# Another order for the first three pipeline steps of a fused scan, state-space and expert kernel, with unread matmuls in two of them

## The edit

The three filling steps get functions of their own. On TensorE the z matmuls of step 0 are spread differently (one group behind the variance, two behind the drive), the D term and the y rows are summed in step 2 ahead of its drive, and the wait for `post` and the biases moves into step 3 ahead of `open_o`. Steps 1 and 2 get 3, 5 and 4 bf16 matmuls whose result nobody reads. ScalarE casts the expert weights in step 1, VectorE splits `b2` ahead of step 0, and in steps 1 and 2 VectorE has another order: the B scale ahead of `turn_back`, and the routing choice (`pick`) ahead of the products. In step 3 the first expert matmuls come ahead of the centring.

```diff
-        FIRST_STEPS, OTHER_STEPS = (0, 1), range(2, chunks + 4)
+        FILL_STEPS, FULL_STEPS = (0, 1, 2), range(3, chunks + 4)
...
+            def stay_warm(n):
+                for _ in range(n):
+                    mm(bank_h[0], neg_eye[:, :], parts[:, PARTS - 1, :])
+
+            def fill_step(half, i):
+                a, y, b = [stage(i, lag) for lag in range(3)]
+                centers(i, a, b)
+                if i:
+                    stay_warm(3)
+                if b is not None:
+                    variance(B, b, bank_vb[:, 0:W0], sqB)
+                variance(A, a, bank_v, sqA)
+                if i == 0:
+                    last_fill(0)
+                if i:
+                    stay_warm(5)
+                if b is not None:
+                    route(half, b)
+                    times_D(LAST, None)
+                    for j in range(3):
+                        to_channels(LAST, j)
+                drive(a)
+                if i == 0:
+                    last_fill(1)
+                    last_fill(2)
+                    pe.wait_ge(s_zev, FILLS * TILES_G * gbase[LAYERS])
+                if y is not None:
+                    output(y)
+                if i:
+                    stay_warm(4)
+                if b is not None:
+                    turn(b)
...
             def step(half, i):
-                if a is not None:
-                    center(A, a, bank_x)
-                if b is not None:
-                    center(B, b, bank_xb[:, 0:W0])
+                if e != 0:
+                    centers(i, a, b)
+                else:
+                    pe.wait_ge(m_expand, 1)
                 if e is not None:
                     up(other, e, 0)
-                if known_below(i, 1):
-                    last_fill(0)
+                if e == 0:
+                    centers(i, a, b)
...
-                if known_below(i, 1):
-                    last_fill(1)
-                    last_fill(2)
+                if e == 0:
+                    pe.wait_ge(s_post, gbase[LAYERS])
+                    pe.wait_ge(m_b2, 8)
                 if e is not None:
                     open_o(e)
...
-            mix_steps(FIRST_STEPS, step)
-            times_D(LAST, None)
-            for i in range(3):
-                to_channels(LAST, i)
-            pe.wait_ge(s_zev, FILLS * TILES_G * gbase[LAYERS])
-            pe.wait_ge(s_post, gbase[LAYERS])
-            pe.wait_ge(m_expand, 1)
-            pe.wait_ge(m_b2, 8)
-            mix_steps(OTHER_STEPS, step)
+            mix_steps(FILL_STEPS, fill_step)
+            mix_steps(FULL_STEPS, step)
...
@@ VectorE
+            def fill_step(half, i):
+                a, y, b = [stage(i, lag) for lag in range(3)]
+                if y is not None:
+                    scans(y)
+                if b is not None:
+                    scale(B, b, bank_xb[:, 0:W0], rsB, uB[half])
+                if y is not None:
+                    turn_back(y)
+                scale(A, a, bank_x, rsA, uA)
+                if b is not None:
+                    pick(b)
+                products(a)
+                if y is not None:
+                    add_output(y)
+                skip(a)
```

More of the change, by code:

```diff
@@ L633, in down, with centers @@
                 last.then_inc(B["down"], 1)
-            def step(half, i):
-                a, y, b, e = [stage(i, lag) for lag in range(4)]
-                other = 1 - half
+            def centers(i, a, b):
                 if a is not None:
@@ L641, in step @@
                     center(B, b, bank_xb[:, 0:W0])
+            def stay_warm(n):
[29 more added lines that the diff above has]
+                    turn(b)
+            def step(half, i):
+                a, y, b, e = [stage(i, lag) for lag in range(4)]
+                other = 1 - half
+                if e != 0:
+                    centers(i, a, b)
+                else:
+                    pe.wait_ge(m_expand, 1)
                 if e is not None:
                     up(other, e, 0)
-                if known_below(i, 1):
-                    last_fill(0)
+                if e == 0:
+                    centers(i, a, b)
                 if a is not None:
@@ L893, in step @@
                     inverse_std(B, b, bank_vb[:, 0:W0], lnB, rsB)
-                if known_below(i, 1):
-                    for j in range(FILLS):
-                        read_z(LAST, 1, TILES_G - 1, j, last_fills[j][:, :])
                 if e is not None:
@@ L899, in step, with cast_weights @@
                         rectify(e, k)
+            def fill_step(half, i):
+                a, _, b = [stage(i, lag) for lag in range(3)]
+                if b is not None:
+                    square(B, b, bank_xb[:, 0:W0], sqB)
+                square(A, a, bank_x, sqA)
+                if b is not None:
+                    inverse_std(B, b, bank_vb[:, 0:W0], lnB, rsB)
+                inverse_std(A, a, bank_v, lnA, rsA)
+                if i == 0:
+                    for j in range(FILLS):
+                        read_z(LAST, 1, TILES_G - 1, j, last_fills[j][:, :])
+                if i == 1:
+                    cast_weights()
+            def cast_weights():
+                nc.scalar.copy(expand, expand_f.rearrange("p (k m) -> p k m", m=P)).then_inc(m_expand, 1)
+                act.wait_ge(m_b2, 4)
+                for at in range(0, P, D):
+                    second = slice(at + E_FFN, at + D)
+                    nc.scalar.copy(b2_first[second, :], b2_parts[1][second, :]).then_inc(m_b2, 1)
+                    nc.scalar.copy(b2_second[at:at + E_FFN, :], b2_parts[2][at:at + E_FFN, :]).then_inc(m_b2, 1)
             act.wait_ge(m_load, 16 * N_WEIGHTS)
             act.wait_ge(m_set, 2)
[L903 to L910, removed]
+            mix_steps(FILL_STEPS, fill_step)
             post(LAST)
             act.wait_ge(s_pd, 16 * gbase[LAYERS])
-            mix_steps(OTHER_STEPS, step)
+            mix_steps(FULL_STEPS, step)
         @block.vector
@@ L1205, in _ @@
             pool.wait_ge(m_tables, 1)
-            mix_steps(FIRST_STEPS, step)
-            mix_steps(OTHER_STEPS, step)
+            mix_steps(FILL_STEPS, step)
+            mix_steps(FULL_STEPS, step)
 def _lay_out(x):
```

## What the kernel has to compute

```python
def reference(x, ...):                       # x: 128 x 375 x 64
    h = tok(x)                               # three selective-scan layers, 64 channels x 64 states
    h = h + attn(layernorm(h))               # S5 layer, 93 steps, complex state
    h = h + ffn(layernorm(h))                # one of 32 experts per token
    return h

def attn(u):
    Bu = einsum('ph,blh->blp', B_bar, u)
    _, xs = associative_scan(binop, (Lam, Bu), axis=1)
    return 2.0 * einsum('hp,blp->blh', C_tilde, xs).real + D * u

def ffn(x):
    idx = argmax(xf @ router_w.T + router_b, axis=-1)
    h = relu(einsum('nd,ndh->nh', xf, W1[idx]) + b1[idx])
    return relu(einsum('nh,nhd->nd', h, W2[idx]) + b2[idx])
```

## Where the time went without the edit

| | |
|---|---|
| median of 3 runs | 6080.6 us (6077.68 to 6082.5) |
| the profiled execution's own time | 6085.54 us |
| its span | 6083.5 us |
| PE, DVE, ACT, POOL busy | 4701.2, 5963.9, 5010.9, 5893.1 us |
| end of the last scan of the three layers | 5824.3 us |
| first centring of the pipeline (line 566) | 5825.06 us |

### Profiler output for the unedited kernel

How to read it: one execution, slowest core, us unless ns; L and a number is a source line. 1 busy time by engine, 2 the same in 40 slices (tenths; PEclk the granted TensorE clock), 3 DMA queues, 4 the chain that set the end, 5 groups by cost and what they waited for, 6 DMA issues and landing times.

```text
span 6083.5 us, 96879 instructions
## 1 busy us (share of the span) xinstructions
PE 4701.2 (77%) x36042; PEld 1936.1 (32%) x36042; DVE 5963.9 (98%) x4054; ACT 5010.9 (82%) x10251; POOL 5893.1 (97%) x996
## 2 busy tenths in 40 slices
PE   6777777777777777777777777777777777777789
PEld 2333333333333333333333333333333333333333
DVE  8999999999999999999999999999999999999976
ACT  7888888888888888888888888888888888888855
POOL 8999999999999999999999999999999999999953
PEclk9999999999999999999999999999999999999989
DMA  7888888888888888888888888888888888888820
GB/s 256 269 269 269 269 270 269 269 264 268 268 269 269 270 268 270 269 269 269 270 268 270 269 269 265 270 263 264 268 267 267 269 270 272 271 271 271 270 82 16
DMA packets 562183, 1565.53 MB, mean 257 GB/s; under 512 B 172272, under 2 KB 320688, under 8 KB 561584
## 3 DMA queue, kind: packets, MB, share of 16 engines
q1 hardware_dynamic: 561712, 1559.33, 80.1%
HBM read 1468.41 MB, written 90.59 MB: 256 GB/s over the span
## 4 chain that ended last, share of the span: by engine, by line
POOL 55%; DVE 32%; issue 7%; PE 5%; ACT 1%; DMA 0%; SPq 0%; ACTq 0%; DVEq 0%
POOL u L1163 55%; DVE hT L934 31%; PE decay L550 1%; PE decay L608 1%; PE prep_bank L631 1%; PE z_bank L415 0%; PE decay L397 0%; ACT hT L878 0%; DVE dx L945 0%; PE decay L614 0%; PE decay L566 0%; PE prep_bank L503 0%; ACT decay L714 0%; SPq L357 0%; DVE hT L1062 0%
## 5 line engine op out<-in xcount | busy, mean ns | idle before, releaser
L1163 POOL TENSOR_TENSOR u<-u,Bt 128x2976 f32<-128x2976 f32 x896 | 5781.1, 6541 | 32.5 <-DMA u<-dx_rows 32.5
L934 DVE TENSOR_TENSOR_SCAN hT<-decay,u 128x744 f32<-128x744 f32 x3584 | 5739.7, 1678 | 22.7 <-POOL u L1163 12.6
L714 ACT ACTIVATE decay<-decay,a_neg 128x371 f32<-128x371 f32 (+2 forms) x7168 | 3606.3, 546 | 583.3 <-PE decay L397 553.7
L397 PE MATMUL decay<-stk,spread 96*128 96x371 bf16 (+2 forms) x7168 | 1793.0, 333 | 1341.6 <-DVE hT L934 1202.5
L415 PE MATMUL z_bank<-hT,Cst 128*32 128x256 f32 x21472 | 1477.4, 394 | 0.3 <-ACT z_sb L723 0.3
L397 PEld LDWEIGHTS decay<-stk,spread 96*128 96x128 bf16 x7168 | 416.9, 98 | 2841.3 <-DVE hT L934 2661.9
L723 ACT COPY z_sb<-z_bank 128x512 f32<-128x512 f32 x1342 | 792.0, 590 | 267.6 <-PE z_bank L415 267.3
L415 PEld LDWEIGHTS z_bank<-hT,Cst 128*32 128x32 f32 x21472 | 569.0, 111 | 678.7 <-issue 453.6
L425 PE MATMUL z_bank<-stk,spread 96*128 96x372 bf16 x1677 | 355.8, 321 | 0.0
L503 PE MATMUL prep_bank<-tmap,yT 64*128 64x32 f32 (+3 forms) x1344 | 218.3, 284 | 0.9 <-DMA yT<-y_rows 0.9
L503 PEld LDWEIGHTS prep_bank<-tmap,yT 64*128 64x128 f32 x1344 | 180.0, 192 | 112.9 <-issue 111.4
(11 more groups left out here) (150 smaller groups left out, 2499.2 us busy)
## 6 DMA issues: line engine op xcount, KB each, us to landing
u<-dx_rows SPq DMA_DIRECT2D x3584, 372.0 KB, 4.3
delta_parts<-parts SPq DMA_DIRECT2D x112, 279.0 KB, 6.8
stk<-delta_parts SPq DMA_DIRECT2D x112, 279.0 KB, 5.4
y_rows<-z_sb SPq DMA_DIRECT2D x1792, 12.0 KB
yT<-y_rows SPq DMA_DIRECT2D x112, 192.0 KB, 4.6
dx_rows<-dx SPq DMA_DIRECT2D x112, 186.0 KB, 2.9
xT<-in_x SPq DMA_DIRECT2D x64, 186.0 KB, 4.8
xP<-in_x SPq DMA_DIRECT2D x64, 186.0 KB, 4.6
```

Of the source, the lines that this page charges most:

```text
L397: nc.tensor.matmul(slot[:, e, :, 1:], spread[0:PARTS * QR, TILES_G * q + er // TILES_G, :], src[:, er % TILES_G, :, 1:], start=True, stop= ...
L714: last = nc.scalar.activation(bank, bank, ACT.Exp, scale=a_neg[:, l, c:c + 1])
L934: nc.vector.tensor_tensor_scan(hT[q % 2][:, i * PAIR:(i + 1) * PAIR], pair_slot(turn, p), u[c % RING][:, part * PAIR:(part + 1) * PAIR], 0 ...
L1163: tt(here, here, Bt[buf][:, :].unsqueeze(1).broadcast_to([P, 2 * HALVES * CHUNK, W0]), ALU.mult).then_inc(s_u, 1)
```

## On the chip

The edit hardly moved the run time (-0.16%).

The changed kernel takes 6072.79 us (median of 22 runs, 6066.74 to 6080.11) against 6081.1 us (22 runs, 6076.78 to 6084.94) measured beside it. The ratio is 0.9984, 95% interval 0.9978 to 0.999: faster by 0.16% by that ratio, and 8.3 us (0.14%) between the medians. The profiled execution took 6072.96 us, with a span of 6071.2 us.

A forecast was written before the change was run, and what follows sets the result against it. The prediction took the path behind the last scan, up to the start of the full 16-chunk loop, as the bound; 4.7, 1.5 and 1.3 us start step 2 about 7.5 us earlier, about 8 in all: 6072.5 us, range 6066 to 6079.

The forecast's parts named there:

- the y sum: Between steps 1 and 2: moving the y rows' matmuls into step 2 takes 4.7 us off the path to its centring.
- earlier weight preparation and the matmul order: Filling steps: earlier weight preparation and the matmul order in steps 0 and 1 may bring some 1.5 us, an estimate.
- step 2 itself: Step 2, 13.2 us before, stays equal or a little shorter despite 1.54 us of y matmuls; about 8 us in all.
- The clock term: Step 1's drive: if unread matmuls hold the clock, 2.85 us for four matmuls falls towards half, another 1.3 us.
- The loss that was feared: Filling steps: costs exceed the 7.5 us taken out, giving 6083 us; slower by more than 0.2% had chance 0.05.
- three costs on the other side: Unread matmuls queue ahead of ready work at half clock, VectorE's routing choice delays step 3, late y rows hold the drive.

## Looking back

### Why the prediction was right

**The main cause.** Two waits that stood between steps 1 and 2 left the path: the one for the y rows, with their sum and its copy to `y_out`, and the one for VectorE's split of the bias `b2`, with ScalarE's casts behind it. Kernels are compared here by one profiled execution each and two figures: the stretch from the first centring of step 1 to the first variance of step 3, and the tail from the end of the last scan to the end of the span. Moving these two alone, in the kernel before, shortened the stretch from 30.5 to 25.3 us and the tail from 259.2 to 252.7. The whole change brought 22.5 and 250.3. Neither move does it without the other: the y sum moved alone in the kernel before gave a stretch of 28.8 us, and the whole change with only the y sum and its copy put back, the split still early, gave 31.0 and a tail of 258.8 (its y rows also came back 1.2 us later behind the last scan than in the kernel before). The unread matmuls come second. Added to the two moves, with the old order in the steps, they took another 1.3 us off the stretch; leaving them out of the changed kernel made it 4.7 us longer. The 1.3 is not clear of scatter: the same code of step 1 took 8.7 us in one execution and 10.3 in another, as the clock held or fell.

**The time and the sum held, the sum partly by luck.** The prediction added 4.7 us for the y sum, 1.5 for earlier weight preparation and the matmul order, and 1.3 for the clock: 7.5 us for the start of step 2, and about 8 with step 2 itself. Measured were 6072.79 us against a forecast of 6072.5 and, in the traces, 8.9 us off the tail, 8.1 of them in the stretch. Step 2 started 7.3 us earlier, counted from the last scan (26.8 to 19.5 us). But the terms were not of these sizes, and their errors offset one another.

**The step that failed: what held step 2.** The prediction read the wait for `y_out` as a wait for the y rows and gave 4.7 us to moving their sum. Moved alone in the kernel before, that sum won 1.7 us of the stretch. The centring of step 2 did come nearly as much earlier as forecast (step 1 fell from 15.3 to 11.0 us), but the square that follows it stood on ScalarE behind the casts, and step 2 rose from 15.3 to 17.8. The kernel before shows those casts too. This is ScalarE's timeline there:

```profile
5849.27 0.30 ACT L909 COPY spread<-spread 32x128 bf16<-32x128 bf16 x1 [9.36 <-DVE spread L1147]
...
5850.23 0.29 ACT L910 COPY spread<-spread 32x128 bf16<-32x128 bf16 x1
5850.55 0.47 ACT L794 COPY y_out<-prep_bank 128x372 f32<-128x372 f32 x1
```

The y rows' matmuls had ended at 5849.03 (1.54 us from 5847.49). The copy ran at 5850.55, with no idle time of its own in front of it, behind casts that VectorE's split released. The prediction named earlier weight preparation, but put it with the order of steps 0 and 1 at 1.5 us. Moving the bias split on top of the y sum took another 3.5 us off the stretch (28.8 to 25.3): 2.4 us between the centring and the variances of step 2, where the casts had stood, and 1.5 between its drive and its output, which ran at full clock in that execution and partly at half in the other, less 0.4 elsewhere. The releaser of a wait is only the last link; one has to ask what stood in front of that link in its own engine's queue.

**The clock term was named at the wrong size.** The drive of step 1 was to fall from 2.85 us towards half, worth 1.3 us, and did: 1.52. But 1.3 us was not all. In the changed kernel without unread matmuls the y sum took 2.28 instead of 1.54 us, and the drive of step 2 took 2.85 instead of 1.52; step 2 as a whole took 16.7 instead of 13.7. The change had put the y sum ahead of that drive, and so on the path, where half clock is paid in full. The granted clock there was 0.58 in the mean, near the lower of the two levels, 1.2 and 2.4 GHz, against 1.00 with the unread matmuls. The page "TensorE: Matmul & The Clock Gate" of the Trainium skill shows, under "Loop structure matters more than you think", a long wait for a DMA between matmuls after which TensorE goes cold, and a loop whose next matmuls follow at once and which stays warm. The trace agrees for step 1, though the wait there is shorter and for VectorE: TensorE was idle for 2.90 us ahead of a drive at half clock without unread matmuls, and for 2.12 us ahead of one at full clock with them. Other runs show that this is not the whole of it. In step 2 of the kernel before with only the two waits moved, TensorE was idle for 2.05 us ahead of a drive that took 1.52 us, in a kernel without unread matmuls; and in two executions of step 1 with the unread matmuls the clock fell all the same, by the output behind its drive (2.65 and 2.69 us, against 1.46).

**Step 2 itself** was forecast as equal or a little shorter, with a sum added to it. To the first variance of step 3 it took 13.7 us instead of 15.3. TensorE was busy for 10.56 of its first 11.00 us, but 2.39 of these are unread matmuls, so the busy share does not show that TensorE's own work bounds it.

**The loss that was feared** showed only in part. The prediction named three costs on the other side. VectorE's routing choice ahead of the products cost nothing, since it ended at 5849.30 and the drive that the products need ended at about the same time. The y rows came in time: their matmuls followed the D term at 5846.38 with no wait for the DMA. They did hold the drive from 5846.40, when VectorE had its input ready, to 5847.85, which is 1.45 us. Whether that can be won by putting them behind the drive was not tested by itself. Unread matmuls ahead of ready work did cost, 1.3 us, in a run where the clock fell in spite of them.

**Open.** Whether the new order within the steps wins anything by itself: with waits moved and unread matmuls in both, old and new order differ by 1.5 us in the stretch and 0.4 in the tail, in one trace each, and the clock in step 1 differed too. And what decides the clock in step 2: with both waits moved, the old order and no unread matmuls it stayed at 1.00, in one trace; with the new order and none in step 2 it fell in two, to 0.58 and 0.50. That may be the order or chance; these traces do not tell.

### What to carry to other kernels

When a wait is to be taken out, follow its releaser back through that engine's own queue: here two independent chains ended 1.5 us apart, and removing one won 1.7 us of the stretch from step 1 to step 3, where both won 5.3, some of it by the clock. Unread matmuls paid here where half-clock matmuls lay on the path (4.7 us), and cost time where they stood at half clock ahead of ready work (1.3 us); the safe place for them, argued and not tested, is a wait that is there anyway. A change worth 0.15% at the end of a long kernel is better measured from a landmark in the trace than by the whole time, which here moved more by itself.

### What the runs showed of the hardware

The scan loop, the same code in all eight kernels, ended between 5813.7 and 5824.3 us in their profiled executions, a scatter of 10.6 us (0.18%). One kernel alone scatters as much: 22 runs of the changed kernel took 6066.74 to 6080.11 us. The time goes with the mean granted clock of TensorE over the whole run: 0.988 in a run of 6069.40 us and 0.977 in the one of 6080.11, with a correlation of -0.76 over the 22; the earliest end of the loop came at 0.986 and the latest at 0.979. That the clock is the cause was not tested.

VectorE's pair of rotations in `turn_back` took 1.07 and 1.25 us where GpSimd worked beside it in step 1, and 0.72 and 0.53 us in step 2 of the changed kernel, where GpSimd was idle from 5845.09 to 5845.62. The scale of chunk `i-2` (B), put ahead of the pair, had moved it there; what that is worth was not measured by itself.

```profile
5834.10 1.07 DVE L1154 TENSOR_TENSOR u<-hT,tables 128x372 f32<-128x372 f32 x1
...
5835.09 1.25 DVE L1155 TENSOR_TENSOR u<-hT,tables 128x372 f32<-128x372 f32 x1
...
5844.77 0.72 DVE L1154 TENSOR_TENSOR u<-hT,tables 128x372 f32<-128x372 f32 x1
...
5845.41 0.53 DVE L1155 TENSOR_TENSOR u<-hT,tables 128x372 f32<-128x372 f32 x1
```
